# A transformer program on one core: half of an attention's exponentials and its normalized rows moved to ScalarE, transposes put in other banks

**Profile.** The page is one execution under the profiler, slowest core; times in us unless marked ns, Lnnn a source line. Parts: engine busy times, 40 slices in busy tenths (PEclk is TensorE's granted clock), DMA queues, the critical chain, the costliest instruction groups (busy, mean ns, idle before and its releaser), DMA issues. The chain is left out here.

```text
span 1018.8 us, 17183 instructions
## 1 busy us (share of the span) xinstructions
PE 905.3 (89%) x5832; PEld 642.5 (63%) x5832; DVE 722.6 (71%) x1632; ACT 379.2 (37%) x862; POOL 376.2 (37%) x279
## 2 busy tenths in 40 slices
PE   2899989999889976868899889999999839999997
PEld 2788743444478864733578467776767517777787
DVE  6799968887699979878377799999989731222221
ACT  3466640000156556844355143434343303122222
POOL 1676404333577623427355223333324410110111
PEclk9999999999999997979999999999999959999999
DMA  7100079999200009002465651111111284624200
GB/s 224 40 1 0 1 223 306 318 324 310 115 1 1 0 2 270 2 27 106 135 197 166 207 173 51 50 50 31 45 50 40 73 313 168 207 89 163 92 12 20
DMA packets 87258, 117.16 MB, mean 115 GB/s; under 512 B 12464, under 2 KB 75949, under 8 KB 86781
## 3 DMA queue, kind: packets, MB, share of 16 engines
q1 hardware_dynamic: 77455, 88.15, 28.5%
q10 hardware_dynamic: 4408, 15.46, 4.3%
q0 software_dynamic: 5328, 12.70, 3.5%
HBM read 68.08 MB, written 50.16 MB: 116 GB/s over the span
## 5 line engine op out<-in xcount | busy, mean ns | idle before, releaser
L1016 PE MATMUL psum<-m_W,lnT 128*128 128x512 f32 x256 | 114.3, 599 | 1.2 <-DVE acc L928 1.2
L410 POOL TENSOR_TENSOR prob<-prob,a_rden 128x1232 f32<-128x1232 f32 x30 | 67.4, 2248 | 59.8 <-DVE a_rden L506 59.8
L1016 PEld LDWEIGHTS psum<-m_W,lnT 128*128 128x128 f32 x256 | 47.3, 190 | 59.5 <-issue 55.9
L2884 ACT ACTIVATE prob<-psum,x_b 128x320 f32<-128x320 f32 x64 | 33.7, 527 | 124.3 <-PE psum L2938 124.3
L2554 PE MATMUL psum<-g_VW,pT 128*128 128x256 f32 (+1 forms) x320 | 72.9, 383 | 1.8 <-ACT pT L2449 1.0
L2938 PE MATMUL psum<-x_xT,x_w 128*128 128x320 f32 x256 | 72.7, 444 | 1.3 <-DVE x_xT L2811 1.3
L1001 POOL TENSOR_TENSOR m_masked<-m_rel,m_mrow 128x1232 f32<-128x1232 f32 x16 | 42.3, 2644 | 82.9 <-DMA masked_bias<-m_masked 62.2
L2744 POOL DMA_INDIRECT out_x<-x_yt,x_X x20 | 19.8, 992 | 140.8 <-DVE x_yt L2825 140.8
L2554 PEld LDWEIGHTS psum<-g_VW,pT 128*128 128x128 f32 (+1 forms) x320 | 59.6, 190 | 12.2 <-issue 4.6
L2938 PEld LDWEIGHTS psum<-x_xT,x_w 128*128 128x128 f32 x256 | 49.6, 195 | 22.9 <-issue 4.4
L2221 POOL TENSOR_TENSOR g_qr<-g_t 128x1024 f32<-128x1024 f32 x15 | 35.4, 2359 | 76.0 <-DVE g_t L2298 76.0
(11 more groups left out here) (463 smaller groups left out, 2108.1 us busy)
## 6 DMA issues: line engine op xcount, KB each, us to landing
routed_rows<-hole SPq DMA_DIRECT2D x8, 2210.0 KB, 33.9
masked_bias<-m_masked ACTq DMA_DIRECT2D x16, 616.0 KB, 7.4
g_bias<-masked_bias SPq DMA_DIRECT2D x16, 616.0 KB, 3.8
x_w<-in_L_ffn_w SPq DMA_DIRECT2D x16, 512.0 KB, 4.6
x_w<-in_L_ffn_w SPq DMA_DIRECT2D x8, 1024.0 KB, 7.8
m_xb<-routed_rows SPq DMA_DIRECT2D x39, 130.0 KB, 2.2
m_rel<-in_rel_bias ACTq DMA_DIRECT2D x8, 616.0 KB, 9.3
expert_rows<-hole SPq DMA_DIRECT2D x1, 4680.0 KB, 33.5
```

Of the source, the lines that this page charges most:

```text
L410: nc.gpsimd.tensor_tensor(heads(c.prob[b]), heads(c.prob[b]), rden[b][:, :].unsqueeze(2).to_broadcast([P, H, SK]), ALU.mult).then_inc(norm ...
L1016: last = nt.matmul(c.ps[p][:, :], c.lnT[b][:, k * P:(k + 1) * P], W[:, k, p * 512:(p + 1) * 512], start=(k == 0), stop=(k == KC - 1))
```

**Timings so far.**

- time before, median of 3 runs: 1019.61 us (1019.53 to 1022.49)
- span of the profiled execution: 1018.8 us
- PE busy over the span: 905.3 us (89%)
- DVE busy over the span: 722.6 us (71%)
- ACT busy over the span: 379.2 us (37%)
- POOL busy over the span: 376.2 us (37%)

**Reference program.**

```python
x = x + _L3_xattn_ref(_layernorm(x, axis=-1), ctx_1024, L3_xattn_Wq, L3_xattn_Wk, L3_xattn_Wv, L3_xattn_Wo, ...)
# _L3_xattn_ref, B = 2, 16 query heads of 64, 4 key heads:
Q = (q @ Wq).reshape(Bq, Mq, H, D).transpose(0, 2, 1, 3)
...
Q = _apply_rope(Q, cos_q, sin_q)
K = _apply_rope(K, cos_k, sin_k)
K = jnp.repeat(K, GROUPS, axis=1)
V = jnp.repeat(V, GROUPS, axis=1)
scores = jnp.einsum('bhqd,bhkd->bhqk', Q, K) * scale
...
scores = scores + rel_pos_bias[:, rel][None]
scores = jnp.where(m, scores, -1000000000.0)
attn = jax.nn.softmax(scores, axis=-1)
out = jnp.einsum('bhqk,bhkd->bhqd', attn, V)
out = out.transpose(0, 2, 1, 3).reshape(Bq, Mq, H * D)
return out @ Wo
```

**Modification.**

- The transposes of the normalized rows go to bank 4 (one of the two query banks) instead of the ring, after the rotation has read that bank. For tiles 0 to 10 the third part of the probability transposes goes to bank 3; for the later tiles it goes to the ring as before.
- TensorE multiplies probabilities by values before it transposes the normalized rows, and starts each third of that product when its copy is there, in all tiles.
- ScalarE normalizes the rows (Identity with scale 1/std and bias -mean/std; the bias is computed by VectorE per group of tiles).
- For heads 0 to 7 ScalarE takes the exponential with the negated row maximum as bias and sums it in the same instruction, one instruction of 77 columns per head; heads 8 to 15 are shifted by VectorE, exponentiated in one instruction and summed by VectorE, as all 16 were before.
- ScalarE's copy of the transposed rows stands ahead of the last two of those eight instructions. For the last tile the exponentials are no longer split in two halves of heads (all by VectorE's shift).

```diff
     rden = [sb(c, f"g_rden{b}", [P, HB]) for b in range(2)]
-    s = sems(c, "g_", *NORM, "q_ps", "roped", "rope_ok", "qT_ps", "qT_ok", "s_ps",
+    shifts = sb(c, "g_shifts", [P, NT])
+    s = sems(c, "g_", *NORM, "nm_ok", "q_ps", "roped", "rope_ok", "qT_ps", "qT_ok", "s_ps",
              "vw0_in", "s_used", "shifted", "exp_ok", "rd_ok", "p_ok", "pT_ps", "pT_ok", "y_ps", "x_ok", "bias0_in", "bias1_in", "links",
              "vw1_in", "r_in", "r_ve_ok", "r_std_ok", "r_ln_ok", "r_lnT_ps", "r_lnT_ok", "r_lg_ps", "r_lgT_ok", "r_back_ps",
-             "r_up_ok", "p_last", "r_lg_read", "r_oh_ok", "r_pre_ps", "r_pre_read", "r_slot_ok")
+             "r_up_ok", "p_last", "fused_ok", "r_lg_read", "r_oh_ok", "r_pre_ps", "r_pre_read", "r_slot_ok")
     bias_in, vw_in = [s["bias0_in"], s["bias1_in"]], [s["vw0_in"], s["vw1_in"]]
...
     bank_y = c.ps[7]
+    bank_lnT = c.ps[4]
+    beside_ring = lambda i: i + 1 < LOGITS_AT
+    bank_pT = lambda i: [*ring, c.ps[3] if beside_ring(i) else ring[0]]
     heads = lambda t: t[:, 0:HB * SK].rearrange("p (h k) -> p h k", k=SK)
...
-    sides = lambda t: [slice(0, HB)] if t < NT - 1 else [slice(0, HB // 2), slice(HB // 2, HB)]
+    halves = lambda t: [slice(0, HB)] if t < NT - 1 else [slice(0, HB // 2), slice(HB // 2, HB)]
+    FUSED = HB // 2
+    plain = slice(FUSED, HB)
     programs = Programs()
...
             chain(nv.reciprocal(c.rstd[:, v], c.std[:, v]))
+            nv.scalar_tensor_tensor(out=shifts[:, v], in0=c.mean[:, v], scalar=-1.0, in1=c.rstd[:, v],
+                                    op0=ALU.mult, op1=ALU.mult).then_inc(s["nm_ok"], 1)
         add_experts((0,))
...
         inverse(0)
-
-        def layer_norm(i, b):
-            wait(dve, s["lnT_ps"], i - 1)
-            nv.tensor_scalar(c.ln[b][:, :], xt(c, tile(i)), mean_of(c, i), rstd_of(c, i),
-                             ALU.subtract, ALU.mult).then_inc(s["ln_ok"], 1)
-        layer_norm(0, 0)
         add_experts((1, 2, 3))
...
             dve.wait_ge(s["s_used"], t + 1)
-            links(nv.reduce_max(c.mx[:, :], p, AX))
-            for h in sides(t):
-                nv.tensor_tensor(p[:, h], p[:, h], c.mx[:, h].unsqueeze(2).to_broadcast([P, h.stop - h.start, SK]),
-                                 ALU.subtract).then_inc(s["shifted"], 1)
+            links(nv.reduce_max(c.mx[:, :], p, AX, negate=True))
+            nv.tensor_tensor(p[:, plain], p[:, plain], c.mx[:, plain].unsqueeze(2).to_broadcast([P, HB - FUSED, SK]),
+                             ALU.add).then_inc(s["shifted"], 1)
...
             wait(dve, s["p_ok"], t - 1)
-            for u, h in enumerate(sides(t)):
-                dve.wait_ge(s["exp_ok"], t + u + 1)
-                links(nv.reduce_sum(c.den[:, h], p[:, h], AX))
+            dve.wait_ge(s["exp_ok"], t + 1)
+            links(nv.reduce_sum(c.den[:, plain], p[:, plain], AX))
+            dve.wait_ge(s["fused_ok"], t + 1)
             nv.reciprocal(rden[b][:, :], c.den[:, :]).then_inc(s["rd_ok"], 1)
...
                 dve.wait_ge(s["rd_ok"], t + 1)
-                for h in sides(t):
+                for h in halves(t):
                     nv.tensor_tensor(p[:, h], p[:, h], rden[b][:, h].unsqueeze(2).to_broadcast([P, h.stop - h.start, SK]),
...
-        layer_norm(1, 1)
...
                 shift(t, q)
+            if inside(t + 3) and t % 4 == 1:
+                inverse(GROUP_OF[t + 3])
             if inside(t + 7):
...
                 dve.wait_ge(s["x_ok"], t)
-            if inside(t + 3):
-                if t % 4 == 1:
-                    inverse(GROUP_OF[t + 3])
-                layer_norm(t + 3, 1 - b)
             if inside(t - 1):
...
+        def layer_norm(i, b):
+            act.wait_ge(s["nm_ok"], GROUP_OF[i] + 1)
+            wait(act, s["lnT_ps"], i - 1)
+            na.activation(c.ln[b][:, :], xt(c, tile(i)), ACT.Identity, bias=shifts[:, i:i + 1],
+                          scale=rstd_of(c, i)).then_inc(s["ln_ok"], 1)
+        layer_norm(0, 0)
+
         def lnT_copy(i, b):
...
             wait(act, s["q_ps"], i - 1)
-            na.activation(c.lnT[b][:, :], ring[1][:, 0:D], ACT.Copy).then_inc(s["lnT_ok"], 1)
+            na.activation(c.lnT[b][:, :], bank_lnT[:, 0:D], ACT.Copy).then_inc(s["lnT_ok"], 1)
...
         def exps(t, b):
-            for u, h in enumerate(sides(t)):
-                cols = slice(h.start * SK, h.stop * SK)
-                act.wait_ge(s["shifted"], t + u + 1)
-                na.activation(c.prob[b][:, cols], c.prob[b][:, cols], ACT.Exp).then_inc(s["exp_ok"], 1)
+            rest = c.prob[b][:, FUSED * SK:HB * SK]
+            act.wait_ge(s["links"], 2 * t + 1)
+            for h in range(FUSED):
+                if h == 2:
+                    act.wait_ge(s["shifted"], t + 1)
+                    na.activation(rest, rest, ACT.Exp).then_inc(s["exp_ok"], 1)
+                if h == FUSED - 2 and t > 0 and inside(t + 2):
+                    lnT_copy(t + 2, b)
+                p = c.prob[b][:, h * SK:(h + 1) * SK]
+                last = na.activation(p, p, ACT.Exp, bias=c.mx[:, h:h + 1], accum_out=c.den[:, h:h + 1])
+            last.then_inc(s["fused_ok"], 1)
...
                 if u < 2:
-                    ins = na.activation(c.pT[b][:, u * 512:(u + 1) * 512], ring[u][:, :], ACT.Copy)
+                    ins = na.activation(c.pT[b][:, u * 512:(u + 1) * 512], bank_pT(i)[u][:, :], ACT.Copy)
                 else:
-                    na.activation(c.pT[b][:, 8 * P:9 * P], ring[0][:, 0:P], ACT.Copy)
-                    ins = na.activation(c.pT[b][0:LASTB, 9 * P:10 * P], ring[0][0:LASTB, P:2 * P], ACT.Copy)
+                    na.activation(c.pT[b][:, 8 * P:9 * P], bank_pT(i)[2][:, 0:P], ACT.Copy)
+                    ins = na.activation(c.pT[b][0:LASTB, 9 * P:10 * P], bank_pT(i)[2][0:LASTB, P:2 * P], ACT.Copy)
                 ins.then_inc(s["pT_ok"], 1)
...
                 pT_copy(t - 1, 1 - b)
-            if inside(t + 2):
+            if t <= 0:
                 lnT_copy(t + 2, b)
...
                 qT_copy(t + 1, 1 - b)
+            if inside(t + 3) and t >= -1:
+                layer_norm(t + 3, 1 - b)
             route(t)
...
         deviation(1)
+        layer_norm(1, 1)
         for t in range(-1, NT + 1):
...
             pe.wait_ge(s["ln_ok"], i + 1)
-            wait(pe, s["pT_ok"], i * 3 - 7)
+            wait(pe, s["roped"], i)
             for k in range(KC):
-                last = nt.transpose(ring[1][:, k * P:(k + 1) * P], c.ln[b][:, k * P:(k + 1) * P], c.ident[:, :])
+                last = nt.transpose(bank_lnT[:, k * P:(k + 1) * P], c.ln[b][:, k * P:(k + 1) * P], c.ident[:, :])
             last.then_inc(s["lnT_ps"], 1)
...
-                if u == 0:
-                    wait(pe, s["pT_ok"], i * 3 - 3)
-                else:
-                    pe.wait_ge(s["lnT_ok"], min(i + 2, NT) if is_static(i) else i + 2)
+                wait(pe, s["pT_ok"], i * 3 - 5 + u)
                 for m in range(4):
...
                     pe.wait_ge(s["qT_ok"], min(i * 2 + 3 + u, 2 * NT) if is_static(i) else i * 2 + (3 + u))
+                elif beside_ring(i):
+                    pe.wait_ge(s["roped"], i + 3)
                 else:
...
                     w = P if j < NB - 1 else LASTB
-                    last = nt.transpose(ring[u % 2][0:w, (j % 4) * P:(j % 4 + 1) * P],
+                    last = nt.transpose(bank_pT(i)[u][0:w, (j % 4) * P:(j % 4 + 1) * P],
                                         c.prob[b][:, j * P:j * P + w], c.ident[:, :])
...
             for j in range(NB):
-                if j == 0 or (j % 4 == 0 and i == NT - 1):
-                    pe.wait_ge(s["pT_ok"], i * 3 + (j // 4 + 1 if i == NT - 1 else 3))
+                if j % 4 == 0:
+                    pe.wait_ge(s["pT_ok"], i * 3 + (j // 4 + 1))
                 w = P if j < NB - 1 else LASTB
...
                 pe_logits_back(c, r, 1, c.ps[4]).then_inc(s["r_back_ps"], 1)
+            if inside(t - 1):
+                output(t - 1, 1 - b)
             if inside(t + 2):
                 lnT(t + 2, b)
-            if inside(t - 1):
-                output(t - 1, 1 - b)
             if inside(t + 1):
...
             route(t)

```

**Outcome.** New time over old: 0.9928, so faster.

| | median us | ratio to before, 95% interval |
|---|---|---|
| before | 1020.17 (4 runs, 1019.53 to 1022.49) | |
| changed | 1013.82 (4 runs, 1011.95 to 1015.09) | 0.9928 [0.9909, 0.9947] |

A forecast was written before the change was run, and what follows sets the result against it. TensorE's own work was taken as the floor. Savings of about 4 us (third transposes), 1.5 (row transposes) and 1 (start, small gaps), less 0.5 (last tile), net 6 us: 1013.5 us, between 1008 and 1018.

The forecast's parts named there:

- TensorE's own work is the floor, only its gaps can go, 10.2 us in all: Changed stage, 600 to 810 us: TensorE keeps all its work; only its 10.2 us of gaps before three groups can go.
- The third transposes of tiles 0 to 10 stop waiting, about 4 us: Probability transposes: the third part no longer waits for ScalarE to empty a ring bank, saving about 4 of 5.3 us.
- The row transposes' gap mostly goes, 1.5 us: TensorE's idle time before the transposes of the normalized rows, 1.9 us, mostly goes, saving 1.5 us.
- The start gains 1 us: Start of the stage and other small gaps: 1 us saved together.
- The last tile loses 0.5 us: Last tile: its exponentials, no longer split, cost about 0.5 us.
- VectorE's relief becomes idle time: VectorE is relieved of over 3 us a step, but nearly all becomes idle time, as TensorE has no room below its work.
- The rival: Accumulating exponentials at twice 0.26 us delay the row copy and queries about 0.6 us in 13 steps: 8 us, ending at 1021.5.

**Why the prediction came out right, and which term of its sum did not.**

The main cause: TensorE was the limit of the attention's steps and lost time between transposing the probabilities and multiplying them by the values. The change cut that hop, with the transposes of the normalized rows counted in, from 2.40 to 1.66 us and the step from 13.20 to 12.46 us. Two of its parts do this, and neither gives all of it alone. The first is one wait: the product now starts at ScalarE's first copy of three. With that wait alone set back to all three copies, and the rest of the change kept, the kernel took 1022.29 us, no faster than before (ratio 1.0010 [0.9991, 1.0030]). The second is that the row transposes no longer wait for a ring bank: with the engines' new split and the finer wait, but the old banks and order, the step was 12.90 us and the kernel took 1015.39 us (0.9943 [0.9921, 0.9965]); with the new banks added to that, and the order still the old one, the step was 12.23 us and the kernel took 1009.37 us (0.9893 [0.9868, 0.9919]). The finer wait in the kernel before, with nothing else, was not tried.

- **"TensorE's own work is the floor, only its gaps can go, 10.2 us in all": held in direction, not as a bound.** With only the work moved from VectorE to ScalarE the step stayed at 13.20 us (1020.22 us, 0.9989 [0.9969, 1.0009]), although VectorE's busy time in a 20 us stretch fell from 19.26 to 15.56 us. But the kernel with the rows' transposes in bank 4 and ahead of the product needed 11.0 us less from the scores of tile 1 to those of tile 15, more than all the gaps of the sum; the third point says why.
- **"The third transposes of tiles 0 to 10 stop waiting, about 4 us": this term of the sum failed.** With the third part back on the ring in every tile the kernel took 1013.63 us (0.9923 [0.9894, 0.9951]). The wait had returned, 0.31 us a step, and cost 0.10, some 1 us in 11 steps: with or without it, the product has to wait for ScalarE's first copy, and the transposes only fill that wait. The 5.3 us that the profile puts before these transposes were idle time, but not time that the step would be shorter by.
- **"The row transposes' gap mostly goes, 1.5 us": the place was right, the size too small, and the neighbouring gap before the product was not counted.** The kernel before showed 0.31, 0.14 and 0.06 us of TensorE idle in the hop of a step, 0.51 in all; starts show that 0.74 could be saved. A busy stretch whose end is modelled covers part of a wait, so the idle column is no upper bound: for the same 65 instructions of a step the profile gives TensorE 12.68 us busy of 13.20 before and 12.28 of 12.46 now. Over the scores of tile 1 to 15 the gain was 8.9 us, where 5.5 were forecast.
- **"The start gains 1 us": it lost 1.2 us in the profiled execution**, from the loads that open the stage to the scores of tile 1. From the scores of tile 0 to those of tile 1 the kernel before took 9.47 us. The changed kernel with the third part back on the ring, whose clock stayed at 1.00 there, took 10.15: ScalarE's copy of the rotated queries stands behind the eight exponentials, and the scores of tile 1 waited 0.51 us for it. So 0.68 us are lost there with a full clock. The changed kernel itself took 10.93. TensorE's granted clock was 0.61 there between 596 and 598 us and 0.53 from 598 to 600, that is at the lower of its two levels (1.2 GHz of 2.4) for most of that time, after an idle stretch of 1.93 us; the step's query transposes took 1.76 us instead of 0.92 and the queries 4.07 instead of 3.44. The 0.78 us between 10.15 and 10.93 go with that fall, and none of it lasted: the scores of tile 2 came 24.34 us behind those of tile 0 in both of these kernels. Why the clock fell stays open. With the third part on the ring it stayed at 1.00 behind an idle stretch of the same 1.93 us, and in the kernel before behind one of 2.63 us.
- **"The last tile loses 0.5 us": it gained 0.7 us**, 17.16 to 16.46 us from its scores to its residual. Before, VectorE worked through shift, router and sums in turn; now ScalarE sums half of the heads meanwhile. With only the engines' work moved it was 16.66 us, and with only banks, order and waits changed 17.27.
- **"VectorE's relief becomes idle time": half right.** Alone it brings nothing that can be told, but without it the shorter hop brings only about half: with banks, order and waits changed and VectorE's work left as it was, the kernel took 1017.62 us (0.9964 [0.9944, 0.9984]), with steps of 12.65 us instead of 12.46, and of 13.58 and 16.67 us where VectorE has more to do (1.6 us of the last are a fall of TensorE's granted clock to 0.52). Part of VectorE's time was a normalization that takes 0.40 us by itself (589 us of the trace before) and 2.16 us beside GpSimd's multiplication (651.17 to 653.33 us, GpSimd's from 650.93 to 653.18). The Trainium skill, SBUF — State Buffer, Who interferes with whom, says that VectorE and GpSimd share a pair of ports as an exclusive lock and that such an instruction can be shut out until the other ends; these two durations agree.
- **The rival (accumulating exponentials hold up the queries, 8 us) did not come, but in two places.** One of 77 columns takes 0.35 us and its read of the accumulator 0.19, but the next one starts 0.34 us after it, not 0.52; TensorE's queries waited for the copied rows 0.5 us in the whole stage. The copy of the rotated queries, behind all eight, did hold up the scores of tile 1, above, and those of tile 15, by 1.05 us. The prediction took 0.26 us from a copy, and 0.35 was measured. The Trainium skill, ScalarE: Activation LUTs, What ACT_TABLE_LOAD costs, gives about 280 ns plus 0.833 ns a column for an instruction with a bias from memory; an estimate from that is 344 ns at 77 columns, and the trace's 347 ns agree.

So the place was forecast rightly, and the total was close by luck: an overrated term (4 us for a wait worth 1 at most), an underrated hop, and signs turned round at the start and the end made up for each other. What the new order brings is negative: with the row transposes put back ahead of the product, in bank 4, and ScalarE's copy of them ahead of the exponentials, the kernel took 1009.37 us, with steps of 12.23 us instead of 12.46.

**What to carry to other kernels.**

Where an engine is full, follow its steps from start to start and ask at each hand-over which copy the next instruction really needs; with one wait for all parts instead of one per part the whole gain was gone here, and the wait per part by itself, with another wait left in the same hop, gave 0.30 of 0.74 us a step. An idle row in front of an instruction is a gain only if what follows could start at once: look one hand-over further before adding it to the sum. Where two engines are both near 100% busy, relieving one may bring nothing and relieving the other only half, as here: look at both before choosing.

**What was not expected of the hardware.**

- The same code ahead of the stage ended 8 us apart in the profiled executions: the loads that open the stage were issued between 568.4 and 576.4 us. Steps within the stage repeat to some hundredths of a microsecond, so they tell small changes better than whole times do.
- TensorE's granted clock fell within the steps in two of these executions: after an idle stretch of 1.93 us in the changed kernel, which cost 0.78 us at tile 1 and nothing by tile 2, and after one of 2.07 us in the kernel with only banks, order and waits changed, where a product took 6.01 us instead of 4.40. In a third it fell before the first scores (0.50 between 584 and 586 us). Idle stretches of 1.93 and 2.63 us in other executions left it at 1.00, so the idle time alone doesn't tell when it falls.
